# Row maxima taken pair by pair, GpSimd's row additions gated by the MLP, and a graph-attention tail carried into the next sequence

### What does this kernel compute?

```python
# per sequence; x is 256 x 256
# L0: modulated layer norm, 16-head attention, MLP
h = modulate(layernorm(x)); q, k, v = split(h @ W_qkv)              # 16 heads of 64
x = x + g_msa * (softmax(q k^T / 8) v @ W_out + b_out)
x = x + g_mlp * (gelu(modulate(layernorm(x)) @ W1 + b1) @ W2 + b2)  # 1024 wide
# L1: graph attention in two directions over the first 20 tokens
s = [x, cond] @ W_self.T + b_self
x = x + relu(s + gat(s, A, ...) + gat(s, A^T, ...))
# L2: linear attention; softmax of q over d, of k over tokens
y = softmax(q) @ (softmax(k)^T v)
x = x + cond * (silu(modulate(layernorm(y))) @ out_W + out_b)
# L3: FiLM'd rms norm, one-head attention, MLP
x = x + softmax(Q K^T / 16) V @ proj_w + proj_b
x = x + gelu(film(rmsnorm(x)) @ mlp_w1 + b1) @ mlp_w2 + b2          # 1024 wide
```

### What was edited?

- VectorE takes the maxima of both heads of a pair in the even slot (`hd` even: heads `hd+2` and `hd+3`), and none in the odd slot.
- GpSimd's xr2 (the gated bias row added to x_mid), and xr6 and xr4 behind it in its program, wait until TensorE has done the MLP's first product (up0).
- lin_kexp goes from ahead of v's copy to behind the copy of h_mid (norm_t0) in slot 3.
- prelude_z goes from slot 10 to slot 11, and z2 ahead of gat_kvw in slot 10.
- In slot 16 gat_o goes out; place 17 is now o3, gat_o. gat_t goes from place 17 to the start of slot 1 of the next body ("late"), o3 from slot 1 of the next body into place 17.

```diff
--- before.py
+++ after.py
@@ -101,12 +101,12 @@
 
 LAST_PLACE = 17
 STEPS = {
-    (1, "A"): (("lin", "stats1"), ("lin", "z1"), ("end", "o3"), ("mid", "attn_proj")),
+    (1, "A"): (("late", "gat_t"), ("lin", "stats1"), ("lin", "z1"), ("mid", "attn_proj")),
     (1, "C"): (("lin", "norm_t1"),),
     (2, "A"): (("end", "proj3"),),
     (2, "C"): (("mid", "z0"), ("lin", "lin_k")),
-    (3, "A"): (("end", "z4"), ("lin", "lin_kexp")),
-    (3, "C"): (("mid", "norm_t0"), ("end", "norm_t4")),
+    (3, "A"): (("end", "z4"),),
+    (3, "C"): (("mid", "norm_t0"), ("lin", "lin_kexp"), ("end", "norm_t4")),
     (4, "A"): (("mid", "up0"), ("end", "up3_0")),
     (4, "C"): (("mid", "up1"), ("mid", "down0"), ("end", "up3_1"), ("end", "down3_0"), ("mid", "up2"), ("mid", "down1"),
                ("end", "up3_2"), ("end", "down3_1"), ("mid", "up3"), ("mid", "down2"), ("end", "up3_3"), ("end", "down3_2"),
@@ -120,7 +120,7 @@
     (8, "A"): (("lin", "lin_ctx"),),
     (8, "C"): (("mid", "gat_k"),),
     (9, "A"): (("mid", "gat_q0"), ("lin", "lin_y")),
-    (10, "A"): (("mid", "gat_kvw"), ("lin", "z2")),
+    (10, "A"): (("lin", "z2"), ("mid", "gat_kvw")),
     (10, "C"): (("lin", "norm_t2"),),
     (11, "A"): (("mid", "gat_q1"),),
     (11, "C"): (("lin", "lin_out"),),
@@ -132,8 +132,8 @@
     (14, "C"): (("mid", "gat_exp1"), ("l3", "v3"), ("l3", "s3"), ("mid", "gat_n1")),
     (15, "A"): (("mid", "gat_e10"), ("mid", "gat_e11")),
     (15, "C"): (("l3", "p3_n"),),
-    (16, "A"): (("mid", "gat_o"), ("l3", "p3_t")),
-    (17, "A"): (("mid", "gat_t"),),
+    (16, "A"): (("l3", "p3_t"),),
+    (17, "A"): (("l3", "o3"), ("mid", "gat_o")),
 }
 
 
@@ -734,7 +734,7 @@
                         "down3_0": down(0), "down3_1": down(1), "down3_2": down(2), "down3": down(3)}
 
             def body(i, front, middle, rear, rear_end, pre):
-                mids = mid_steps(i - 1) if middle else {}
+                mids, lates = mid_steps(i - 1) if middle else {}, mid_steps(i - 2) if rear else {}
                 lins, l3s = (lin_steps(i - 2), l3_steps(i - 2)) if rear else ({}, {})
                 ends = l3_steps(i - 3) if rear_end else {}
 
@@ -742,6 +742,8 @@
                     for part, name in STEPS.get((place, position), ()):
                         if part == "mid" and name in mids:
                             mids[name]().then_inc(pe_mid, 1)
+                        if part == "late" and name in lates:
+                            lates[name]().then_inc(pe_mid, 1)
                         if part == "lin" and name in lins:
                             lins[name]().then_inc(pe_lin, 1)
                         if part == "l3" and name in l3s:
@@ -970,10 +972,10 @@
                         "up3_0": gelu(0), "up3_1": gelu(1), "up3_2": gelu(2), "up3_3": gelu(3)}
 
             def body(i, front, middle, rear, rear_end, pre):
-                mids = mid_steps(i - 1) if middle else {}
+                mids, lates = mid_steps(i - 1) if middle else {}, mid_steps(i - 2) if rear else {}
                 lins, l3s = (lin_steps(i - 2), l3_steps(i - 2)) if rear else ({}, {})
                 ends = l3_steps(i - 3) if rear_end else {}
-                parts = {"mid": mids, "lin": lins, "l3": l3s, "end": ends}
+                parts = {"mid": mids, "late": lates, "lin": lins, "l3": l3s, "end": ends}
 
                 if middle:
                     copy_o(PAIRS - 1, i - 1)
@@ -1366,23 +1368,24 @@
                 return {"z3": zed(3), "v3": v3, "s3": s3, "p3_n": p3_n, "proj3": proj3, "z4": zed(4), "down3": down3}
 
             def body(i, front, middle, rear, rear_end, pre):
-                mids = mid_steps(i - 1) if middle else {}
+                mids, lates = mid_steps(i - 1) if middle else {}, mid_steps(i - 2) if rear else {}
                 lins, l3s = (lin_steps(i - 2), l3_steps(i - 2)) if rear else ({}, {})
                 ends = l3_steps(i - 3) if rear_end else {}
-                parts = {"mid": mids, "lin": lins, "l3": l3s, "end": ends}
+                parts = {"mid": mids, "late": lates, "lin": lins, "l3": l3s, "end": ends}
 
                 for hd in range(HEADS):
                     if front and hd + 1 < HEADS:
                         normalise(hd + 1, i)
                     elif pre:
                         normalise(0, i + 1)
-                    if front and hd + 2 < HEADS:
-                        maxes(hd + 2, i)
-                    elif pre:
-                        maxes(hd + 2 - HEADS, i + 1)
+                    for ahead in ((hd + 2, hd + 3) if hd % 2 == 0 else ()):
+                        if front and ahead < HEADS:
+                            maxes(ahead, i)
+                        elif pre and ahead >= HEADS:
+                            maxes(ahead - HEADS, i + 1)
                     if hd == 7 and pre:
                         prelude_stats(i + 1)
-                    if hd == 9 and pre:
+                    if hd == 10 and pre:
                         prelude_z(i + 1)
                     run_steps(hd + 1, "A", parts)
                     run_steps(hd + 1, "C", parts)
@@ -1434,6 +1437,7 @@
 
                 def xr2():
                     pool.wait_ge(dve_mid, D("z0"))
+                    pool.wait_ge(pe_mid, step_at(PE_MID, "up0", b))
                     pool.wait_ge(rows_in, 16 * b + 16)
                     if b >= 2:
                         pool.wait_ge(pool_lin, count_at(POOL_LIN, "xr4", b - 2))
```

### Where does the old version spend its time?

How to read it: one execution, slowest core, us unless ns; L and a number is a source line. 1 busy time by engine, 2 the same in 40 slices (tenths; PEclk the granted TensorE clock), 3 DMA queues, 4 the chain that set the end, 5 groups by cost and what they waited for, 6 DMA issues and landing times.

```text
span 4192.1 us, 57776 instructions
## 1 busy us (share of the span) xinstructions
PE 3915.4 (93%) x22110; PEld 3196.0 (76%) x22110; DVE 2168.1 (52%) x5419; ACT 1985.5 (47%) x5193; POOL 490.2 (12%) x773
## 2 busy tenths in 40 slices
PE   6999999999999999999999999999999999999986
PEld 4777777777777777777778777778777778777765
DVE  2454556454556554555555555555555545565542
ACT  3554445444455444454544454544454544454422
POOL 0011111011111011111011110011110111110111
PEclk9999999999999999999999999999999999999998
DMA  4000000000000000000000000000000000000000
GB/s 184 6 13 14 15 13 13 14 8 14 15 13 13 13 9 14 15 13 13 7 15 14 15 13 13 7 15 14 15 13 13 7 15 14 15 13 13 5 11 5
DMA packets 33424, 69.49 MB, mean 17 GB/s; under 512 B 4192, under 2 KB 12384, under 8 KB 32384
## 3 DMA queue, kind: packets, MB, share of 16 engines
q1 hardware_dynamic: 33152, 65.81, 5.0%
HBM read 57.31 MB, written 8.49 MB: 16 GB/s over the span
## 4 chain that ended last, share of the span: by engine, by line
PE 74%; DVE 18%; ACT 6%; issue 2%; POOL 0%; DMA 0%; SPq 0%; DVEq 0%; POOLq 0%
PE ps_b L431 8%; PE ps_m L431 8%; PE ps_p L462 7%; PE ps_m L423 7%; PE ps_b L423 6%; PE ps_b L440 5%; PE ps_m L440 5%; PE ps_s L476 5%; PE ps_t L496 5%; PE ps_t L415 4%; DVE probs L1105 3%; PE ps_p L423 3%; ACT probs L820 2%; DVE neg_max L1097 2%; PE ps_m L597 2%
## 5 line engine op out<-in xcount | busy, mean ns | idle before, releaser
L820 ACT ACTIVATE probs<-ps_s,neg_max 128x256 f32<-128x256 f32 x1024 | 477.1, 474 | 373.2 <-DVE neg_max L1097 372.8
L462 PE MATMUL ps_p<-ha,w_wqkv 128*128 128x256 f32 x2048 | 489.6, 382 | 3.1 <-ACT ha L804 1.1
L826 ACT ACTIVATE probs_t<-ps_t 128x512 f32<-128x512 f32 x512 | 307.6, 601 | 365.8 <-PE ps_t L415 365.8
L462 PEld LDWEIGHTS ps_p<-ha,w_wqkv 128*128 128x128 f32 x2048 | 382.5, 192 | 53.7 <-ACT v L815 2.0
L1152 DVE TENSOR_TENSOR x_mid<-ps_m,mod_rows 128x512 f32<-128x512 f32 x32 | 22.1, 692 | 736.7 <-PE ps_m L440 736.7
L1105 DVE TENSOR_SCALAR probs<-probs,row_rec 128x256 f32<-128x256 f32 x1024 | 388.9, 422 | 18.2
L1097 DVE TENSOR_REDUCE neg_max<-ps_s 128x2 f32<-128x512 f32 x512 | 350.7, 685 | 65.8 <-PE ps_s L476 61.1
L415 PE MATMUL ps_t<-masks,probs 128*128 128x128 f32 x2048 | 320.5, 279 | 8.9 <-issue 2.2
L415 PEld LDWEIGHTS ps_t<-masks,probs 128*128 128x128 f32 x2048 | 230.5, 141 | 107.4 <-issue 85.4
L476 PE MATMUL ps_s<-qk 64*128 64x256 f32 x2048 | 290.7, 402 | 8.1 <-ACT qk L815 6.1
L431 PE MATMUL ps_m<-h_mid,w_w 128*128 128x256 f32 x1024 | 247.1, 384 | 51.9 <-ACT h_mid L804 51.9
(11 more groups left out here) (203 smaller groups left out, 6871.9 us busy)
## 6 DMA issues: line engine op xcount, KB each, us to landing
adj<-in_adj SPq DMA_DIRECT2D x32, 440.0 KB, 4.5
xa<-in_x SPq DMA_DIRECT2D x32, 256.0 KB, 2.7
mod_rows<-mod_rows_scratch SPq DMA_DIRECT2D x32, 256.0 KB, 3.7
out<-tmp_l SPq DMA_DIRECT2D x32, 256.0 KB, 2.0
w_w<-in_w SPq DMA_DIRECT2D x4, 1024.0 KB, 11.0
g_msa<-mod_rows_scratch SPq DMA_DIRECT2D x32, 128.0 KB, 2.9
cond_row<-in_cond SPq DMA_DIRECT2D x32, 128.0 KB, 3.1
tmp<-in_w_mod SPq DMA_DIRECT2D x13, 256.0 KB, 2.7
```

What stands on the lines that cost most here:

```text
L462: last = mm(bank_p[:, c, :], w["wqkv"][:, kk, c * INNER + k * P:c * INNER + k * P + P], ha[:, kk, :], start=(kk == 0), stop=(kk == 1))
L820: last = go(probs[:, hd % 2, tt, :], ps_s[:, hd % 2, tt * TOK:(tt + 1) * TOK], ACT.Exp, bias=neg_max[:, hd % 4, tt:tt + 1], accum_out=row_ ...
L826: go(probs_t[:, hd % 2], ps_t[:].rearrange("p (a b) -> p a b", a=2), ACT.Copy).then_inc(probs_copied, 1)
```

### How fast was the old version?

| what | value |
|---|---|
| median of 3 runs | 4191.29 us (4188.47 to 4193.79) |
| profiled execution | 4194.25 us, its span 4192.1 us |
| TensorE (PE) matmul busy | 3915.4 us, 93% |
| VectorE (DVE) busy | 2168.1 us, 52% |
| ScalarE (ACT) busy | 1985.5 us, 47% |
| GpSimd (POOL) busy | 490.2 us, 12% |
| chain that ended last | PE 74%, DVE 18%, ACT 6%, issue 2% |
| 126 us from the middle of the span | PE 120.04, DVE 67.24, ACT 61.40, POOL 15.34 us busy; granted clock 1.00 |

### What was predicted before the run?

TensorE was taken to bound the kernel, working 120 us of each period of about 126 us. Minus 1.25, minus 1.2, 0 and plus 1.2 us per sequence, times 31, gave minus 39 us: 4153 us, between 4100 and 4192.

### Did it help?

About level: a run takes 0.43% more time than it did.

The changed kernel takes 4209.6 us (median of 5 runs, 4204.3 to 4211.5) against 4188.5 us: a ratio of 1.0043, 95% interval 1.0028 to 1.0058, so 0.4% slower.

A forecast was written before the change was run, and what follows sets the result against it.

The forecast's parts named there:

- The copy of h_mid, the MLP's input, comes earlier: Before the MLPs: h_mid comes 1.5 us earlier, ScalarE's queue gives some back; minus 1.25 us per sequence.
- z2, the normalised rows of the linear attention, no longer makes TensorE wait in slot 10: Slot 10: z2 no longer stands behind prelude_z, vbd and a maximum, so its wait of 1.2 us goes.
- The wait of 2.4 us at the transposes into ps_p only moves to q3: At ps_p the 2.4 us wait goes, but VectorE's unchanged chain makes q3 wait instead: 0; without that, about 4080 us.
- A new wait at o3: Slot 17: o3 waits 2.3 us for ScalarE's copy, against 0.8 to 1.1 us at gat_o and gat_t: plus 1.2 us.
- The sum, minus 39 us: Whole kernel: minus 1.25 us per sequence, times 31, giving 4153 us.
- slower: Whole kernel: first two gains do not reach TensorE while o3's wait stands; about 4228 us; slower had chance 0.12.

### Why was the prediction wrong?

The prediction was 4153 us, within 4100 to 4192, and the kernel took 4209.6 us, 0.4% slower than before. The waits came as forecast; the clock did not. In what follows a fall is a stretch of 3.4 us, in a few cases 6.8 us, in which TensorE's granted clock is 0.50 (1.2 GHz) instead of 1.00 (2.4 GHz). Falls are counted while the pipeline is full, without the last 226 us of a span. A period is the time of one sequence.

**The main cause.** The change makes TensorE stand still 33.0 us less in all, but its same matmuls are busy 43.1 us longer (3958.5 against 3915.4 us), because the granted clock falls once per sequence or more: 34 falls, where the kernel before has none. All 34 begin within 1.5 us after TensorE resumes from one of the two waits that the change leaves or makes: 25 behind 2.0 us at o3, the product of L3's turned probabilities with its values, and 9 behind 2.4 us at q3, the product that makes L3's queries. A period of the changed kernel takes 124.95 us with no fall (one period), 126.6 with one fall of 3.4 us, 128.3 with two such or one of 6.8 us, and 129.9 with one of each, so 3.4 us at the lower clock cost about 1.65 us. All but one of the periods from 240 us on have a fall; the kernel before had 126.31 us with none. This gives an estimate of the outcome: the falls, 38 times 3.4 us in all, cost 38 x 1.65 = 63 us, the shorter period saves 31 x 1.36 = 42 us, and the 21 us left are what the medians differ by.

**What brought most of it is one pair of steps in the wrong order.** o3 needs ScalarE's copy of the probabilities that TensorE has just turned (step p3_t), and nothing stands between the two on TensorE. With gat_o, a step of the graph attention that depends on neither, put ahead of o3 and nothing else altered, the wait vanished, the falls went from 34 to 6, and the kernel took 4099.9 us: 110 us less than the change, 2.1% less than before. Of the 105.6 us between the two profiled spans, 56.7 us are idle time and 48.9 us matmul time. With the tail (o3, gat_o, gat_t) moved alone on the kernel before, it took 4264.0 us, 1.8% more.

Point by point:

- *The copy of h_mid, the MLP's input, comes earlier: minus 1.25 us per sequence.* Right. With GpSimd's additions held until the MLPs, the scaling of probabilities takes 0.62 instead of 2.18 us, and the wait fell from 51.9 to 9.9 us in all, 1.35 us each. With the maxima changed alone one scaling still took 2.07 us and 37.0 us of the wait were left, so the maxima brought 14.9 of the 42 us. The rest is shared between the held additions and lin_kexp, which were not tried apart. In the kernel before, that scaling ran from 1986.37 to 1988.55 us, and GpSimd worked beside it until 1988.39 us. The Trainium skill's page "SBUF — State Buffer", section "Who interferes with whom", says that VectorE and GpSimd share one pair of ports, and that when a VectorE instruction is in a mode that needs it, the engine that issues first holds the pair for its whole instruction and the other is blocked. By that rule, the trace agrees.
- *z2, the normalised rows of the linear attention, no longer makes TensorE wait in slot 10: minus 1.2 us.* Right. The wait went from 40.5 to 9.0 us in all, and in the five sequences from 1900 to 2500 us it is gone; the 9.0 us left are three long ones. The maxima alone brought 18.3 of these 31.5 us.
- *The wait of 2.4 us at the transposes into ps_p only moves to q3: 0.* Right, to the hundredth: 2.40 us at ps_p before, 2.40 us at q3 after. With the maxima changed alone it moved as well, so it is they that move it. That VectorE's own chain sets q3 is read from one sequence of the trace after: VectorE works without a break from 2070.98 us to the pair's maximum at 2076.00, while the scores for it were made by 2072.5; the exponentials and then h_l's copy at 2077.63 follow.
- *A new wait at o3, plus 1.2 us net.* Right. It is 2.0 us where 2.3 was forecast; the tail moved alone lengthens a period without falls by 1.20 us, from 126.31 to 127.51 us.
- *The sum, minus 39 us.* Right as a sum of waits: idle time fell by 33.0 us, and the fall-free period by 1.36 us, or 42 us in 31 sequences. Wrong as a time. The step that failed is one that the prediction never wrote down: that every matmul goes on taking what it took, since the kernel before shows a granted clock of 1.00 in the 126 us read from its middle. The matmuls took 43.1 us longer instead; without that the span would be 4159 us. The range was drawn around errors in the waits and left no room for it. The prediction did give "slower" a chance of 0.12, but for gains that do not reach TensorE, and these gains did.

**Whether a given wait brings a fall is not read from the wait.** I first held that the wait at o3 does harm by its place. It doesn't, as such: the wait of 2.4 us at ps_p, with the same work before and behind it, brought no fall in 29 sequences in the kernel before, 4 when TensorE turned x_mid twice (four more transposes per sequence elsewhere, period 126.55 us), and 26 when it turned x_mid five times (sixteen more, 127.90 us). In the last the median rose by 82.3 us: 32 x 1.59 = 51 us of it are the longer fall-free period, and the 31 us left go with the falls, though 26 times the 1.55 us of one there would be 40 us. And within one kernel, that with gat_o ahead of o3, 29 equal waits of 2.40 us at q3 brought 6 falls, one in every fifth sequence; with o3, gat_o and gat_t back in their places of before it was 14, one in every second. So the moment at which a wait comes round decides as well. A further rival, a clock that falls because the kernel as a whole waits less, is excluded: the kernel with the least idleness (187.0 us) has 6 falls, and the one with 274.9 us has 26. The Trainium skill's page "TensorE: Matmul & The Clock Gate", section "Part 1: The HAM clock gate", says that the gate goes by how busy the engine has been of late, and that its watch is free-running, not reset by a kernel, so that the moment at which the clock first rises varies with where that watch stands. By that rule, carried over from a kernel's start to its middle, these runs agree. They show no rule by which I could have told beforehand the 34 falls of the change. Open is also how many of them would be left with the wait at o3 and none at q3: this was not tried.

### What carries over to other kernels?

When TensorE is busy nine tenths of the time and its clock is full, price every wait that a change leaves or makes twice: once as idle time, and once as a possible fall of the clock behind it (here about 1.65 us for a wait of 2.0 or 2.4 us), since a wait that was harmless in one kernel brought falls in another whose period was 1.6 us longer. Hold idle and busy time of TensorE apart in both traces before explaining a difference. And put a step that needs another engine's answer behind a piece of independent work as long as that answer takes: gat_o's 1.7 us ahead of o3 turned a loss of 0.4% into a gain of 2.1%.

### What was not expected of the hardware?

- In an engine otherwise busy 94% of the time, an idle time of 2.0 us was followed in 25 of 29 sequences by a fall of the granted clock to 0.50. The fall began 0.0 to 1.4 us after work had resumed, lasted 3.4 us (four times 6.8 us), and cost about 1.65 us for each 3.4 us.
- The same wait of 2.40 us brought 0, 4 and 26 falls in 29 sequences with periods of 126.31, 126.55 and 127.90 us. In a fourth kernel, with a period of 123.22 us, a wait of the same length before another product brought a fall in every fifth sequence.
- Added work at a full clock lengthened the period by less than it takes by itself: four more transposes of 128 x 128, 0.44 us of work (eight take 1.04 us where four take 0.60), by 0.24 us, and sixteen more, 1.75 us, by 1.59 us. The idle times that took up the rest were not looked for.
